# A two-layer LSTM graph kernel: two of three sigmoids stay in PSUM, and the third becomes an instruction of its own

### Which function is being tuned?

```python
def _lstm_last(seq, wih, whh, bih, bhh):        # seq: 16 x 4096 x 128
    def step(carry, x_t):
        h, c = carry
        g = x_t @ wih.T + h @ whh.T + b         # 4096 x 512
        i, f, gg, o = jnp.split(g, 4, axis=-1)
        c = jax.nn.sigmoid(f) * c + jax.nn.sigmoid(i) * jnp.tanh(gg)
        h = jax.nn.sigmoid(o) * jnp.tanh(c)
        return ((h, c), None)
    ...
def _sage_conv(x, src, wih, whh, bih, bhh, wl, bl, wr):
    msgs = x[src].reshape(n, d, c)
    aggr = _lstm_last(jnp.swapaxes(msgs, 0, 1), wih, whh, bih, bhh)
    return aggr @ wl.T + bl + x @ wr.T
h = relu(_sage_conv(x, ...)); out = _sage_conv(h, ...); return _layernorm(x + out)
```

### What does the change do?

ScalarE writes the sigmoids of f and i in place, over their own PSUM banks, and VectorE's product reads them there beside c and g in SBUF. The sigmoid of o still goes to SBUF (`sig_o`), in an instruction of its own after the tanh of g. TensorE now waits for `banks_read`, which VectorE's product raises, before it writes a set of banks again. The first step of each layer does the same with its product of i and g.

```diff
-        sig = sb("sig", [P, SIGSLOTS, 3, TILE])
+        sig_o = sb("sig_o", [P, SIGSLOTS, TILE])
@@ TensorE, gates_step (the other waits for banks alike)
-                    pe.wait_ge(acts_ready, tile - 1)
+                    pe.wait_ge(banks_read, tile - 1)
@@ ScalarE, act_first
-                        to = sig[:, j % SIGSLOTS, k, :] if k < 3 else cg[:, NT + j % 2, :]
+                        to = (ps[:, bank, :], ps[:, bank + 1, :], sig_o[:, j % SIGSLOTS, :], cg[:, NT + j % 2, :])[k]
@@ ScalarE, act_step
-                    nc.scalar.activation(sig[:, j % SIGSLOTS, :, :], ps[:, bank:bank + 3, :], ACT.Sigmoid,
+                    nc.scalar.activation(ps[:, bank:bank + 2, :], ps[:, bank:bank + 2, :], ACT.Sigmoid,
                                          scale=1.0 / Z_SCALE)
                     nc.scalar.activation(cg[:, NT + j % 2, :], ps[:, bank + 3, :], ACT.Tanh,
+                                         scale=1.0 / Z_SCALE)
+                    nc.scalar.activation(sig_o[:, j % SIGSLOTS, :], ps[:, bank + 2, :], ACT.Sigmoid,
                                          scale=1.0 / Z_SCALE).then_inc(acts_ready, 1)
@@ VectorE, h_start and h_split
-                ... sig[:, j % SIGSLOTS, 2, :] ...
+                ... sig_o[:, j % SIGSLOTS, :] ...
@@ VectorE, state_first
-                    nc.vector.tensor_tensor(cg[:, j, :], sig[:, j % SIGSLOTS, 1, :], cg[:, NT + j % 2, :], ALU.mult
+                    nc.vector.tensor_tensor(cg[:, j, :], ps[:, j % 2 * NQ + 1, :], cg[:, NT + j % 2, :], ALU.mult
                                             ).then_inc(c_ready, 1)
+                    dve.wait_ge(c_ready, tile + 1)
+                    dve.sem_inc(banks_read, 1)
@@ VectorE, state_step
-                    nc.vector.tensor_tensor(prod[:, j % 2, :, :], sig[:, j % SIGSLOTS, 0:2, :],
-                                            cg[:, j:g + 1:g - j, :], ALU.mult).then_inc(prod_ready, 1)
+                    nc.vector.tensor_tensor(prod[:, j % 2, :, :], ps[:, j % 2 * NQ:j % 2 * NQ + 2, :],
+                                            cg[:, j:g + 1:g - j, :], ALU.mult).then_inc(banks_read, 1)
                     h_start(tile - 1, (j - 1) % NT)
-                    dve.wait_ge(prod_ready, tile + 1 - NT * (layer + 1))
+                    dve.wait_ge(banks_read, tile + 1)
```

More of the change, by code:

```diff
@@ L129, in sage_lstm_resnorm_kernel @@
         acts_ready = sem("acts_ready")
-        prod_ready = sem("prod_ready")
+        banks_read = sem("banks_read")
         c_ready = sem("c_ready")
@@ L352, in first_step @@
                     if j >= 2:
-                        pe.wait_ge(acts_ready, layer * TILES + j - 1)
+                        pe.wait_ge(banks_read, layer * TILES + j - 1)
                     gates(layer, WIH, j, j % 2 * NQ, True)
@@ L410, in _ @@
             for j in range(NT):
-                pe.wait_ge(acts_ready, TILES if j >= 4 else TILES - 1)
+                pe.wait_ge(banks_read, TILES if j >= 4 else TILES - 1)
                 for m, (w, part) in enumerate(PARTS):
@@ L433, in _ @@
             for k in range(NT):
-                pe.wait_ge(acts_ready, 2 * TILES if k >= 4 else 2 * TILES - 1)
+                pe.wait_ge(banks_read, 2 * TILES if k >= 4 else 2 * TILES - 1)
                 pe.wait_ge(h_ready, 2 * TILES - NT + k + 1)
@@ L589, in h_start @@
                 dve.wait_ge(tanc_ready, tile + 1)
-                nc.vector.scalar_tensor_tensor(h32[:, j % 2, :], sig[:, j % SIGSLOTS, 2, :], H_SCALE, tanc[:, j % 2, :],
+                nc.vector.scalar_tensor_tensor(h32[:, j % 2, :], sig_o[:, j % SIGSLOTS, :], H_SCALE, tanc[:, j % 2, :],
                                                ALU.mult, ALU.mult).then_inc(h32_ready, 1)
             def h_split(tile, j):
-                nc.vector.scalar_tensor_tensor(h_hi[:, tl(j)], sig[:, j % SIGSLOTS, 2, :], H_SCALE, tanc[:, j % 2, :],
+                nc.vector.scalar_tensor_tensor(h_hi[:, tl(j)], sig_o[:, j % SIGSLOTS, :], H_SCALE, tanc[:, j % 2, :],
                                                ALU.mult, ALU.mult).then_inc(hi_ready, 1)
```

### Where does the old version spend its time?

One profiled execution on the slowest core, in us unless ns is written; L12 is line 12 of the kernel. 1 busy time (PEld: TensorE's weight loads), 2 busy tenths in 40 slices (PEclk: granted clock), 3 DMA queues, 4 the chain that ended last, 5 costly groups with the idle time before them and its releaser, 6 DMA issues.

```text
span 2956.2 us, 40476 instructions
## 1 busy us (share of the span) xinstructions
PE 2387.6 (81%) x14660; PEld 1497.8 (51%) x14660; DVE 2003.8 (68%) x2757; ACT 1309.9 (44%) x1659; POOL 2257.0 (76%) x2062
## 2 busy tenths in 40 slices
PE   8988888888888888888888888888888888888885
PEld 4555555555555555555445555555555555555554
DVE  7766666666666666666776666666666666666667
ACT  5444444444444444444444444444444444444444
POOL 6777777777777777777477777777777777777774
PEclk9999999999999999999999999999999999999998
DMA  8666666666666666666466666666666666666663
GB/s 268 183 187 187 186 187 187 186 186 186 186 186 187 186 187 187 186 187 185 144 219 187 186 187 186 187 186 186 187 185 187 185 187 186 187 186 187 187 186 111
DMA packets 174671, 550.78 MB, mean 186 GB/s; under 512 B 36144, under 2 KB 38832, under 8 KB 174640
## 3 DMA queue, kind: packets, MB, share of 16 engines
q0 software_dynamic: 160768, 524.42, 63.0%
q1 hardware_dynamic: 13056, 25.24, 2.3%
q10 hardware_dynamic: 816, 0.79, 0.1%
HBM read 529.34 MB, written 20.97 MB: 186 GB/s over the span
## 4 chain that ended last, share of the span: by engine, by line
POOL 75%; issue 21%; PE 2%; DVE 1%; DMA 1%; ACT 0%; ACTq 0%; DVEq 0%; POOLq 0%
POOL rows L270 73%; POOL cg L256 2%; PE ps L332 1%; DVE cg L629 0%; DMA rows<-table,idx 0%; DVE stats L693 0%; PE ps L369 0%; PE ps L414 0%; DVE x_in L689 0%; PE ps L418 0%; DMA idx<-in_src 0%; DVE prod L624 0%; PE ps L386 0%; DMA cg<-in_x,idx 0%; DVE h L590 0%
## 5 line engine op out<-in xcount | busy, mean ns | idle before, releaser
L270 POOL DMA_INDIRECT rows<-table,idx x1984 | 2185.0, 1101 | 609.8 <-issue 603.8
L510 ACT ACTIVATE sig<-ps 128x1536 f32<-128x1536 f32 x496 | 719.7, 1451 | 1549.4 <-PE ps L332 1544.3
L369 PE MATMUL ps<-ident,rows 128*128 128x128 f32 x7936 | 972.5, 276 | 517.5 <-DMA rows<-table,idx 517.5
L369 PEld LDWEIGHTS ps<-ident,rows 128*128 128x128 f32 x7936 | 858.7, 140 | 756.2 <-issue 711.3
L624 DVE TENSOR_TENSOR prod<-sig,cg 128x1024 f32<-128x1024 f32 x496 | 607.6, 1225 | 852.1 <-ACT cg L512 852.1
L332 PE MATMUL ps<-h_hi,w_hi 128*128 128x512 f16 x2048 | 776.2, 379 | 3.6 <-DVE h_lo L606 3.3
L332 PE MATMUL ps<-h_lo,w_hi 128*128 128x512 f16 x2048 | 776.2, 379 | 0.0
L332 PE MATMUL ps<-h_hi,w_lo 128*128 128x512 f16 x2048 | 776.2, 379 | 0.0
L598 DVE TENSOR_TENSOR h_lo<-h,h_hi 128x512 f16<-128x512 f32 x512 | 354.4, 692 | 53.3
L594 DVE SCALAR_TENSOR_TENSOR h_hi<-sig,tanc 128x512 f16<-128x512 f32 x512 | 369.8, 722 | 0.0
L590 DVE SCALAR_TENSOR_TENSOR h<-sig,tanc 128x512 f32<-128x512 f32 x512 | 350.1, 684 | 0.0
(11 more groups left out here) (68 smaller groups left out, 333.1 us busy)
## 6 DMA issues: line engine op xcount, KB each, us to landing
rows<-table,idx POOLq DMA_INDIRECT x1984, 3.7
table<-rows SPq DMA_DIRECT2D x32, 512.0 KB, 6.5
x_in<-in_x SPq DMA_DIRECT2D x8, 256.0 KB, 8.4
h_rows<-prod SPq DMA_DIRECT2D x8, 256.0 KB, 2.0
out<-x_in SPq DMA_DIRECT2D x8, 256.0 KB, 2.0
idx<-in_src SPq DMA_DIRECT2D x1, 512.0 KB, 4.3
cg<-in_x,idx POOLq DMA_INDIRECT x32, 5.9
w_in<-in_L_gnn_conv_whh SPq DMA_DIRECT2D x2, 256.0 KB
```

Of the source, the lines that this page charges most:

```text
L270: nc.gpsimd.indirect_dma_start(rows[:, slot, b, :], None, table[layer], bass.IndirectOffsetOnAxis(idx[:, n, t:t + 1].bitcast(u32), 0)).the ...
L369: last = nc.tensor.matmul(ps[:, bank + q, blk(b)], rows[:, slot, b, blk(q)], ident[:, :], start=b == 0, stop=False, is_transpose=True, ski ...
L510: nc.scalar.activation(sig[:, j % SIGSLOTS, :, :], ps[:, bank:bank + 3, :], ACT.Sigmoid, scale=1.0 / Z_SCALE)
```

### How long did it take before?

| what | value |
|---|---|
| time, median of 3 | 2957.77 us |
| profiled execution, its time | 2958.24 us |
| its span | 2956.2 us |
| granted TensorE clock | 0.995 |
| TensorE matmul busy | 2387.6 us (81%) |
| VectorE busy | 2003.8 us (68%) |
| ScalarE busy | 1309.9 us (44%) |
| GpSimd busy | 2257.0 us (76%) |
| chain that ended last, by engine | POOL 75%, issue 21%, PE 2% |

### What was predicted before the run?

GpSimd's gathers were taken to bound the kernel. With a floor of 4.98 us per tile and 0.3 us of holding left, each tile takes 0.33 us less: 496 x 0.33 = 164 us off, giving 2794 us, range 2725 to 2860.

### Faster or slower?

The edit saved 5.6% of the run time.

The changed kernel takes 2792.87 us, the median of 4 runs (2789.21 to 2794.85), against 2957.57 us before: a ratio of 0.9442, 95% interval 0.9426 to 0.9459. That is 165 us less. The profiled execution has a span of 2793.0 us at a granted clock of 0.995, the same clock as before.

The account below looks back on a forecast made before the run.

Parts of the forecast that it names:

- the gathers bound the kernel: GpSimd's 1,984 gathers, 1,101 ns each with 0.30 us between, set the pace: 5.62 us per tile on 496 tiles.
- the running VectorE instruction holds a gather if both inputs are in SBUF: A gather starting inside such an instruction is held until it ends: 1.53 us inside the product, against 0.94 us alone.
- the product makes most of the holding: VectorE's product, longest of five such instructions, should cause most of the 0.63 us per tile that gathers are held.
- about half of the holding, 0.3 us per tile of four gathers, stays: After the change, 0.3 us of holding per tile is left on GpSimd's gathers, an estimate of half of today's.
- 0.63 us per tile: Holding of GpSimd's gathers before the change: their mean is 0.157 us above 0.944, or 0.63 us per tile.
- the four instructions of a tile other than the product: VectorE's other instructions with both inputs in SBUF, about 2.4 us per tile, remain and fall on other gathers.
- ScalarE's third instruction and the later release of the banks cost nothing: ScalarE's extra instruction and the banks' later release lie beside the gathers' path; banks are read over 2 us early.
- TensorE's slack in the table steps: TensorE was said to have over 0.5 us of slack in each tile.
- The way to the other side: Gathers lock onto VectorE's four remaining instructions, 0.8 us per tile against 0.63, giving 3042 us; slower by over 0.2%: chance 0.04.

### Why was the prediction right?

The prediction was 2794 us, and 2792.87 were measured. Main cause: VectorE's product holds up GpSimd's indirect DMAs, the gathers, that start inside it when both of its inputs are in SBUF, and with one input in PSUM it doesn't. The gathers bound the kernel, so the change of their mean, from 1101 to 1017 ns, is nearly the whole change of the time: 1984 x 0.084 = 167 us, and 165 were gained. With ScalarE left as changed and only the product's first input taken from SBUF again (a constant buffer), the kernel took 2965.63 us, where the kernel before took 2951.14 on the same chip.

- **That the gathers bound the kernel.** Right. GpSimd's gathers and the idle time before them make up 2794.8 of 2956.2 us before and 2630.9 of 2793.0 after, and the change in their busy and idle time (168.1 less and 4.2 more) is the change of the span, 163.2 us.
- **That the running VectorE instruction holds a gather if both inputs are in SBUF.** Right. It was read from gathers of 0.94 us inside subtractions with one input in PSUM, and one of 1.53 us inside the product. From 300 to 1300 us of the changed kernel 154 gathers started inside the product and took 0.947 us on average, and 176 took 1.430 before. With the two multiplications that form h and its float16 part h_hi on PSUM as well, the gathers that started inside them took 0.948, and the kernel took 2740.14 us. The prediction left out a condition: the instruction has to be under way already when the gather starts. A gather that starts together with the multiplication for h_hi, both of whose inputs are in SBUF, is not held (177 of them before, 0.947 us on average). The Trainium skill has the rule in its page "SBUF — State Buffer", section "Who interferes with whom": a VectorE instruction with two SBUF inputs contends with a GpSimd instruction that reads SBUF (these gathers read their indices there), and one with at most one SBUF input, outside VectorE's performance modes that use two ports, does not. The traces agree, with 1.430 and 0.947 us.
- **That the product makes most of the holding.** Right: of the time that the gathers took beyond 0.945 us each in those 1000 us, 112.0 us in sum, 85.4 us were inside the product.
- **That about half of the holding, 0.3 us per tile of four gathers, stays.** Right in size, and by luck: 4 x (1.017 - 0.944) = 0.29 us. It was an estimate that rested on no row. Before, the instructions other than the product held 0.15 us per tile (26.6 of the 112.0 us, and so that share of 0.63 us per tile). After, in those 1000 us, what is held lies mostly on the multiplication for h (34.7 of 52.7 us), which held next to nothing before (0.5 us): the gathers now come at other moments of VectorE's sequence. The forecast of the time hangs on this term, and no row of the kernel before could fix it. The prediction also took the four instructions of a tile other than the product for about 2.4 us; by their means of 684, 704, 722 and 692 ns they are busy for 2.80. Its sum does not use that figure.
- **That ScalarE's third instruction and the later release of the banks cost nothing.** Wrong, by a little. In the changed kernel GpSimd's idle time before the gathers grew by 4.2 us, where nothing was put down for it. With these parts of the change alone, and the sigmoids of f and i in SBUF, the kernel took 2968.55 us against 2951.14 before on the same chip, 1.0058 of it, or about 17 us more. The traces of the two kernels, 2967.0 and 2956.2 us long, differ by 10.8 us: the gathers took 1104 and not 1101 ns (5.2 us in sum), and GpSimd's idle time before them grew by 5.9 us, of which 4.4 are one wait for a free row buffer early in layer 1 that grew from 3.0 to 7.4 us. The other 6 us are that the kernel before was itself faster in that series (2951.14 and 2957.57 us), for a reason that stays open. TensorE's slack in the table steps was there: from 500 to 1000 us of the changed kernel it waited for nothing but the gathers' data, 66.3 us in 95 waits. So the hit within 2 us is partly errors against each other: the product's operand is worth 174 us by the two traces (2967.0 less 2793.0), or 181 by the ratios (0.9442 / 1.0058 = 0.939), where 164 were forecast, and the rest of the change gives 11 to 17 back.
- **The way to the other side**, that the gathers fall onto the four remaining instructions and are held 0.8 us per tile, did not come: the holding fell from 0.63 to 0.29 us per tile.

### What carries over to other kernels?

Where GpSimd issues indirect DMAs back to back and sets the pace, look at the spread of their durations, not at their mean: lay the long ones beside VectorE's timeline and see whether they start inside a VectorE instruction with two SBUF inputs and end a fixed time after it (0.82 us here). Then move one of its inputs to PSUM, the longest instruction first, even if VectorE itself gets no faster for it: the product took 1225 ns before and 1224 after, and the kernel's time fell by 5.6%. Count on part of the gain only, since gathers that come at other moments meet the other instructions (0.29 us per tile of 0.63 stayed), and look at what the move costs elsewhere (11 to 17 us here, at most 0.6%).

### What did the runs show of the hardware?

- A held gather ends 0.80 to 0.83 us after the VectorE instruction in all 175 cases of one held by the product from 300 to 1300 us before, and 0.81 to 0.83 us after it in the changed kernel behind h, h_lo and the sum. A free one takes 0.94 to 0.97 us. So it needs what it is held for only near its start, and one that starts in the last 0.1 us of an instruction is hardly longer. The longest hold seen in those 1000 us before made one 1.91 us.
- To hold a gather, the VectorE instruction has to be under way by a few hundredths of a microsecond when the gather starts. Before, one that started 0.03 us into the product took 0.95 us, and one that started 0.13 us into it took 1.91. In the changed kernel one that started 0.04 us into the sum took 1.46.
- The price for VectorE when the gather comes first is small. Before, a gather and the multiplication for h_hi often start at the same moment, and then the gather takes its 0.94 us and the multiplication 0.72 in place of 0.68:

```profile
906.02 0.72 DVE L594 SCALAR_TENSOR_TENSOR h_hi<-sig,tanc 128x512 f16<-128x512 f32 x1
906.02 0.94 POOL L270 DMA_INDIRECT rows<-table,idx  x1 [0.30 <-issue]
```

  177 gathers of those 1000 us started within 0.01 us of h_hi and were not held. On average h_hi fell from 722 to 688 ns with the change, and h, which gathers now meet in its place, rose from 684 to 705.
- Sigmoids written by ScalarE over their own PSUM banks cost no more than sigmoids written to SBUF: 1008 ns for 1024 elements per partition in PSUM, 1024 ns with SBUF as the destination.
